# Padding two experts a transfer, an earlier split of the first weights, and four early scatter columns in an attention and mixture-of-experts kernel

## The chip, the cores and the metric

The kernel runs on one core of a Trainium2 chip. The time is the device time of one execution in microseconds (us), from launch to end. A core has a matrix engine (PE), a vector engine (DVE), a scalar engine (ACT), a general engine (POOL) and a sequencer that only starts transfers and waits (SP). Transfers that SP starts go to one queue, those that POOL starts to another; both are served by the same 16 DMA engines.

## What is computed

One transformer layer in fp32 over 8 batches of 256 tokens with 256 features (2048 tokens):

```python
x = x + attention(layernorm(x))      # 16 heads of 16, causal, with biases
h = layernorm(x)                     # 2048 x 256
probs = softmax(h @ gate_w.T)        # 64 experts
topk_w, topk_idx = top_k(probs, 8)
for e in range(64):                  # w13: 2 x 128 x 256, w2: 256 x 128
    o = (silu(h @ w13[e,:128].T) * (h @ w13[e,128:].T)) @ w2[e].T
    out += combine[:, e, None] * o   # combine is 0 where e was not chosen
x = x + out
```

## The kernel before

**Regions in DRAM.** Each token goes to 8 of 64 experts. The DRAM tensor `routed` has one region of `REG` = 2176 rows an expert; a row has `RW` = 352 floats (1,408 bytes): the token's 256 features, its 64 probabilities and 64 short integers that say where its results go. An expert reads the first `CAP` = 320 rows of its region, whatever its load. So these rows are first filled with padding (zeros, and an index that makes the store skip them): `fill`, L295, sends 112 partitions x 3 rows (336 rows, 462 KB) of the SBUF tile `pad_rows` for each expert, 64 transfers in all, on SP's queue. The results of experts go to the DRAM tensor `pairs`, one row for each token and choice.

**Attention.** `batches` runs ten steps of eight score pairs: step b works on the scores of batch b, on projections of batch b+1, the output projection of batch b-1, and the routing of batch b-2. Queries and keys are split in a rounded and a remaining part, written to DRAM (`parts_out`, L306) and read back in another layout (`stacks`, L314), half a batch (four pairs) at a time. SP's program is one ordered list: `fill` of 8 experts, `parts_out(0)`, both halves of `stacks(0)`, and then, after each score pair (`s0_done`), a fill of two experts; after pair 4 `parts_out(b+1)` and `stacks(b+1, 0)` stand ahead of that fill, after pair 8 `stacks(b+1, 1)`. The fills end in step 3. The first score product of a half (L563) waits for its stacks.

**Scatter.** POOL waits for all fills (L445), then sends the rows of each batch to their experts by 16 indirect transfers (`scatter`, L452: 8 columns k, two tiles of 128 tokens each) as soon as `routable(b)` has probabilities and slots (DVE L1087, L1103, L1107). Slots are sorted so that column 7 has the lowest chosen expert: expert e needs columns 7, 6, ... 7-e of all batches. For the last two batches POOL first sends the columns 7 to 2 of batch 6, then those of batch 7 (`EARLY` = 6), then column 1 and column 0 of both (L484), and then the results of experts 0, 1, ... (`send`, L459).

**Experts.** `rows_in` (L359) on SP loads an expert's rows once its column is done: L366 for experts 0 to 3, L381 for 4 to 7, L382 also for a buffer. PE transposes them (`turn`, L703), ACT rounds them (`xhi`, L872), DVE makes the rest (`xlo`, L1169); weights likewise (`whi` L877, `wlo` L1174). PE's order in step n of `expert` is: `turn` of expert n+1, gate and up products of n, output product of n-1 (L700). ACT scales the output (`osb`, L901). POOL sends it: two transfers an expert (L463), and for every second expert a third that has the last 64 rows of both (L470). DVE may write the indices `tok` (L1199) of expert n only when the sends of expert n-4 from the same buffers have landed, and every later step of DVE is behind that. Before the loop ACT and DVE run `x_out(0, 0)`, `w_out(0, 0)`, `w_out(0, 1)`.

After the last send SP reads `pairs` back in 16 tiles, and DVE adds them up.

Of the kernel before, what the change touches and what calls it, by code (L numbers as in the profile page):

```python
# [8 lines left out]
NE, TOPK, INTER = 64, 8, 128  # L9
P = 128  # L10
# [6 lines left out]
CAPT = 3  # L17
HALF_P = P // 2
CAP = 2 * P + HALF_P
FILL_P, FILL_T = 112, 3  # L20
REG = T + P
PRC = D
RW = D + NE + NE // 2
# [10 lines left out]
MAX_OVER = 115  # L34
STACK_DMAS = 16 * 6
HALF = PAIRS // 2
FIRST_FILLS, STEP_FILLS = 8, 2
EARLY = 6
VALUES_AT = 4
LOOP_B = (2, 6)  # L40

# [4 lines left out]
def program(nc, x, wq, wk, wv, wo, bqk, bv, bo, gate, experts, consts, y):  # L46
# [4 lines left out]
    routed = nc.dram_tensor("routed", [NE * REG, RW], fp32, kind="Internal").ap()  # L51
# [6 lines left out]
    with ctx:  # L58
        def sb(name, shape, dt=fp32):
            return ctx.enter_context(nc.sbuf_tensor(name, shape, dt))  # L60

        def sem(name):
            return ctx.enter_context(nc.semaphore(name))
# [20 lines left out]
        pad_rows = sb("pad_rows", [P, FILL_T, RW])  # L84
# [113 lines left out]
        prefill_done, ranks_ready = sem("prefill_done"), sem("ranks_ready")  # L198
# [26 lines left out]
        def carry_wait(eng):  # L225


            eng.sem_inc(s_held, 1)
# [46 lines left out]
        def unit(b, s):  # L275
            return b * PAIRS + s
# [7 lines left out]
        def _(sp):  # L284
# [9 lines left out]

            def fill(first, n):  # L295

                with sp.Fori(first, first + n) as e:
                    sp.dma_start(routed[bass.ds(e * REG, FILL_P * FILL_T), :].rearrange("(p t) d -> p (t d)", p=FILL_P),
                                 pad_rows[0:FILL_P, :, :].rearrange("p t d -> p (t d)")).then_inc(prefill_done, 16)

            def held(s, value):
                wait(sp, s, value)
# [3 lines left out]
            def parts_out(b):  # L306

                held( stacks_in[1], b * STACK_DMAS)
                for i in range(2):
                    held( qkl_ready[i], b + 1)  # L310
                    sp.dma_start(parts[i].rearrange("v c p t -> p v c t"),
                                 qkp[i][:, :, :].bitcast(fp32).rearrange("p v (c t) -> p v c t", c=DC)).then_inc(qk_out[i], 16)
# [22 lines left out]
            parts_out(0)  # L335
            stacks(0, 0)
            stacks(0, 1)
            filled, peeled = FIRST_FILLS, 0
            while filled < NE:
                for s in range(1, PAIRS + 1):  # L340
                    sp.wait_ge(s0_done, unit(peeled, s))
                    if s == PAIRS // 2:
                        parts_out(peeled + 1)
                        stacks(peeled + 1, 0)
                    if s == PAIRS:
                        stacks(peeled + 1, 1)
                    if filled < NE:
                        fill(filled, STEP_FILLS)
                        filled += STEP_FILLS
                peeled += 1  # L350
            with sp.Fori(peeled, NB - 1) as b:
                parts_out(b + 1)
# [42 lines left out]
            with sp.If(total > 0):  # L395
                with sp.Fori(0, total) as t:
                    row = sp.value_load(over_table[bass.ds(t, 1), 0:1], min_val=0, max_val=NE * REG - P)
                    e = sp.value_load(over_table[bass.ds(t, 1), 1:2], min_val=0, max_val=NE - 1)
# [33 lines left out]
        @block.gpsimd  # L432
        def _(pool):
            pool.memset(qs[:, :, :, :].bitcast(fp32).rearrange("p r s t -> p (r s t)"), 0.0).then_inc(s_empty, 1)
            for i, (part, whole) in enumerate(zip(split, raw)):
                pool.wait_ge(ws_rounded, i + 1)
                pool.tensor_tensor(part[1][:, :, :], whole[:, :, :], part[0][:, :, :].bitcast(fp32), ALU.subtract)\
                    .then_inc(ws_split, 1)
            pool.wait_ge(bias_ready, 1)
            pool.wait_ge(s_x0, 16)  # L440
            pool.wait_ge(s_xrest, 16)
            for b in range(NB):
                pool.tensor_tensor(xb[:, b * QT:b * QT + QT, :], xall[:, b * QT:b * QT + QT, :],
                                   bos[:, :].unsqueeze(1).broadcast_to([P, QT, D]), ALU.add).then_inc(xb_ready, 1)
            pool.wait_ge(prefill_done, 16 * NE)  # L445

            def routable(b):
                pool.wait_ge(rowx_ready, b + 1)
                pool.wait_ge(probs_ready, b + 1)
                pool.wait_ge(slots_ready, b + 1)  # L450

            def scatter(b, ks):  # L452
                for k in ks:
                    for t in range(b * QT, (b + 1) * QT):
                        pool.indirect_dma_start(  # L455
                            out=routed, out_offset=bass.IndirectOffsetOnAxis(ap=slots[:, t, k:k + 1], axis=0),
                            in_=rows[:, t, :], in_offset=None).then_inc(scattered[k], 16)

            def send(q, k):  # L459
                pool.wait_ge(oa_out, q * 4 + k + 1)  # L460
                carry_wait(pool)
                for j in range(2):
                    pool.indirect_dma_start(  # L463
                        out=pairs, out_offset=bass.IndirectOffsetOnAxis(ap=tok[k][:, j:j + 1], axis=0),
                        in_=osb[k][:, j, :], in_offset=None, bounds_check=T * TOPK - 1,
                        oob_is_err=False).then_inc(sent[k], 16)
                if k % 2 == 1:
                    pool.wait_ge(ob_out, q * 4 + k + 1)
                    carry_wait(pool)
                    pool.indirect_dma_start(  # L470
                        out=pairs, out_offset=bass.IndirectOffsetOnAxis(ap=tok_two[k // 2][:, 0:1], axis=0),
                        in_=osb_two[k // 2][:, :], in_offset=None, bounds_check=T * TOPK - 1,
                        oob_is_err=False).then_inc(sent_two[k // 2], 16)


            order = list(reversed(range(TOPK)))
            for b in range(NB - 2):
                routable(b)
                scatter(b, order)
            routable(NB - 2)  # L480
            scatter(NB - 2, order[:EARLY])
            routable(NB - 1)
            scatter(NB - 1, order[:EARLY])
            for i, k in enumerate(order[EARLY:]):  # L484
                for b in range(NB - 2, NB):
                    scatter(b, [k])
                if i > 0:
                    send(0, i - 1)
            for k in range(TOPK - EARLY - 1, 4):
                send(0, k)  # L490
            with pool.Fori(1, NE // 4) as q:
                for k in range(4):
                    send(q, k)
            pool.wait_ge(ov_stored, 16)
            total = pool.value_load(over_table[0:1, 3:4], min_val=0, max_val=MAX_OVER)
            with pool.If(total > 0):
                with pool.Fori(0, total) as t:
                    pool.wait_ge(v_osb, t + 1)
                    carry_wait(pool)
                    pool.indirect_dma_start(  # L500
                        out=pairs, out_offset=bass.IndirectOffsetOnAxis(ap=tok[0][:, 0:1], axis=0),
                        in_=osb[0][:, 0, :], in_offset=None, bounds_check=T * TOPK - 1,
                        oob_is_err=False).then_inc(v_sent, 16)
# [267 lines left out]
        def _(act):  # L771
# [95 lines left out]
            def x_out(q, k):  # L867

                for c in range(DC):
                    act.wait_ge(tx_ps[c], q * 4 + k + 1)  # L870
                    wait(act, u_ps, q * 4 + (k - 1))
                    act.copy(xhi[k % 2][:, c, :], ps_tx[c][:, used(k)]).then_inc(xh_ready[c], 1)  # L872

            def w_out(q, k):
                act.wait_ge(w_in[k], (q + 1) * 16)
                wait(act, ob_ps, q * 4 + (k - 3))
                act.copy(whi[k][:, :], wexp[k][:, :]).then_inc(wh_ready, 1)  # L877

            x_out(0, 0)
            w_out(0, 0)  # L880
            w_out(0, 1)

            def expert(q, k, n):
                e = q * 4 + k
# [31 lines left out]
        def _(dve):  # L916
# [248 lines left out]
            def x_out(q, k):  # L1165

                for c in range(DC):
                    dve.wait_ge(xh_ready[c], q * 4 + k + 1)
                    dve.tensor_tensor(xlo[k % 2][:, c, :], ps_tx[c][:, used(k)], xhi[k % 2][:, c, :].bitcast(fp32),  # L1169
                                      ALU.subtract).then_inc(xl_ready[c], 1)  # L1170

            def w_out(q, k):
                dve.wait_ge(wh_ready, q * 4 + k + 1)
                dve.tensor_tensor(wlo[k][:, :], wexp[k][:, :], whi[k][:, :].bitcast(fp32),  # L1174
                                  ALU.subtract).then_inc(wl_ready, 1)

            x_out(0, 0)
            w_out(0, 0)
            w_out(0, 1)

            def expert(q, k, n):
                e = q * 4 + k
# [31 lines left out]
            with dve.If(total > 0):  # L1214
                with dve.Fori(0, total) as t:
                    e = dve.value_load(over_table[bass.ds(t, 1), 1:2], min_val=0, max_val=NE - 1)
# [70 lines left out]
```

## Time and profile before

| | us |
|---|---|
| median of 3 runs | 652.46 (649.91 to 656.49) |
| the profiled execution | 651.79 |
| its span, first to last instruction | 649.9 |
| PE busy | 465.5 (72%) |
| DVE busy | 468.1 (72%) |
| ACT busy | 379.6 (58%) |
| POOL busy | 328.1 (50%) |
| granted PE clock, mean | 0.863 of full speed |
| DMA | 173.00 MB, mean 266 GB/s |

The profile is of one execution. The span is the time on the core from the first to the last instruction; the 1.9 us between it and the execution's time lie around it. The busy share of an engine is a mean over three unlike stages: attention (to about 311 us), experts (about 324 to 586 us), and the sum of the results (to the end). POOL's busy time for an indirect transfer leaves out a pause of some 0.3 us between two of them, so that a POOL that never waits shows about 78% busy.

### The profile page before, as it was taken

The page shows a single profiled execution, that of the slowest core. Times are in us where ns is not written, and L with a number is a line of the kernel's source. Part 1 is how long each engine was busy: PE and PEld are TensorE (multiplying, and loading weights), DVE is VectorE, ACT ScalarE, POOL GpSimd, SP SyncE. Part 2 cuts the span into 40 slices and gives each one's busy share as a digit, 9 for nine tenths or more (in the row PEclk, how much of TensorE's full clock was granted, in tenths as well). Part 3 has the DMA queues.
Part 4 walks back from the last instruction along what each step waited for, and adds up shares of the span by engine and source line. Part 5 has one row for each costly group of instructions (what it writes and reads, how often), then busy time and mean ns, then how long its engine had stood idle before and what let it go on. Part 6 is the DMA issues. An engine that isn't in the chain of part 4 may idle for free.

```text
span 649.9 us, 13669 instructions
## 1 busy us (share of the span) xinstructions
PE 465.5 (72%) x3577; PEld 425.3 (65%) x3577; DVE 468.1 (72%) x1334; ACT 379.6 (58%) x1159; POOL 328.1 (50%) x305
## 2 busy tenths in 40 slices
PE   1487969687788798864086999999999989971000
PEld 1476858575677676752076999899989989960000
DVE  4345667657488877675675889899888879852777
ACT  2256758656577787661075777787777768730000
POOL 4230000000377777757777677877777667871000
PEclk9867889879698998897579999999999989985555
DMA  8878889889775767554498989999998879935995
GB/s 271 303 249 284 292 264 313 281 290 328 236 259 212 263 220 268 196 174 169 172 299 258 284 282 294 293 300 296 303 301 277 283 244 296 289 130 216 374 369 215
DMA packets 70978, 173.00 MB, mean 266 GB/s; under 512 B 12917, under 2 KB 30741, under 8 KB 68896
## 3 DMA queue, kind: packets, MB, share of 16 engines
q1 hardware_dynamic: 55024, 132.73, 63.1%
q0 software_dynamic: 15920, 39.88, 16.1%
q8 instruction: 14, 0.23, 0.2%
q14 instruction: 20, 0.16, 0.1%
HBM read 91.75 MB, written 85.12 MB: 272 GB/s over the span
## 4 chain that ended last, share of the span: by engine, by line
issue 18%; POOL 15%; DMA 11%; DVE 8%; PE 6%; ACT 3%; POOLq 1%; DVEq 1%; SPq 0%; ACTq 0%
POOL pairs L463 10%; DMA pairs<-osb_two,tok_two 5%; DMA rows<-pairs 4%; POOL routed L455 3%; DMA xall<-pairs 2%; ACT pr L818 2%; POOL pairs L470 1%; PE bank L700 1%; PE bank L550 1%; DVE nm L1028 1%; DVE xlo L1169 1%; PE bank L594 1%; DVE rows L1232 1%; DVE osb_two L1207 1%; ACT osb L901 0%
## 5 line engine op out<-in xcount | busy, mean ns | idle before, releaser
L455 POOL DMA_INDIRECT routed<-rows,slots x128 | 127.3, 994 | 177.8 <-DMA routed<-pad_rows 134.5
L463 POOL DMA_INDIRECT pairs<-osb,tok x128 | 146.6, 1146 | 50.1 <-issue 40.7
L818 ACT ACTIVATE pr<-bank,nm 128x256 f32<-128x256 f32 (+1 forms) x256 | 104.1, 418 | 79.1 <-DVE nm L1028 76.6
L1028 DVE TENSOR_REDUCE nm<-bank 128x2 f32<-128x512 f32 x64 | 44.1, 690 | 64.9 <-PE bank L569 64.1
L700 PE MATMUL bank<-xhi,whi 128*128 128x320 f32 x256 | 85.6, 334 | 0.0
L700 PE MATMUL bank<-xlo,whi 128*128 128x320 f32 x256 | 80.1, 313 | 0.0
L700 PE MATMUL bank<-xhi,wlo 128*128 128x320 f32 x256 | 80.1, 313 | 0.0
L710 PE MATMUL bank<-cst,xt 128*128 128x128 f32 x384 | 55.5, 282 | 31.8 <-DMA xt<-routed 17.9
L710 PEld LDWEIGHTS bank<-cst,xt 128*128 128x128 f32 x384 | 43.4, 145 | 37.9 <-issue 19.2
L1169 DVE TENSOR_TENSOR xlo<-bank,xhi 128x320 fp32r<-128x320 f32 x128 | 56.5, 480 | 7.9 <-ACT xhi L872 6.7
L1174 DVE TENSOR_TENSOR wlo<-wexp,whi 128x768 fp32r<-128x768 f32 x64 | 60.6, 948 | 0.2 <-ACT whi L877 0.2
L895 ACT CAST hhi<-hT 128x320 fp32r<-128x320 f32 x64 | 29.4, 460 | 53.3 <-DVE hT L1188 53.3
L872 ACT CAST xhi<-bank 128x320 fp32r<-128x320 f32 x128 | 48.4, 435 | 17.8 <-PE bank L710 17.6
L700 PE MATMUL bank<-whi,hhi 128*128 128x256 f32 x192 | 54.6, 284 | 0.6 <-DVE hlo L1192 0.6
L700 PE MATMUL bank<-whi,hlo 128*128 128x256 f32 x192 | 54.5, 284 | 0.0
L700 PE MATMUL bank<-wlo,hhi 128*128 128x256 f32 x192 | 54.3, 283 | 0.0
L901 ACT ACTIVATE osb<-bank,wgt 128x256 f32<-128x256 f32 x128 | 53.4, 468 | 0.9 <-PE bank L700 0.9
L877 ACT CAST whi<-wexp 128x768 fp32r<-128x768 f32 x64 | 53.8, 842 | 0.0
L567 PE MATMUL bank<-k_stack,q_stack 128*128 128x128 f32 x128 | 29.5, 317 | 33.1 <-ACT pr L818 32.0
L579 PE MATMUL bank<-cst,pr 128*128 128x128 f32 x256 | 52.0, 299 | 0.8 <-ACT pr L818 0.6
L818 ACT ACTIVATION_READ_ACCUMULATOR pr<-bank,nm 128x1 f32 x256 | 51.7, 202 | 0.0
L563 PE MATMUL bank<-k_stack,q_stack 128*128 128x256 f32 x128 | 33.5, 346 | 23.7 <-DMA k_stack<-parts 23.7
(172 smaller groups left out, 1294.9 us busy)
## 6 DMA issues: line engine op xcount, KB each, us to landing
routed<-pad_rows SPq DMA_DIRECT2D x64, 462.0 KB, 5.5
wexp<-experts_dram SPq DMA_DIRECT2D x65, 384.0 KB, 3.5
xt<-routed SPq DMA_DIRECT2D x64, 352.0 KB, 3.5
q_stack<-parts SPq DMA_DIRECT2D x64, 128.0 KB
k_stack<-parts SPq DMA_DIRECT2D x32, 256.0 KB
xall<-pairs SPq DMA_DIRECT2D x8, 1024.0 KB, 7.0
rows<-pairs SPq DMA_DIRECT2D x8, 1024.0 KB, 7.3
xt<-routed SPq DMA_DIRECT2D x64, 88.0 KB, 4.1
```

Of the source, the lines that this page charges most:

```text
L455: pool.indirect_dma_start(out=routed, out_offset=bass.IndirectOffsetOnAxis(ap=slots[:, t, k:k + 1], axis=0), in_=rows[:, t, :], in_offset= ...
L463: pool.indirect_dma_start(out=pairs, out_offset=bass.IndirectOffsetOnAxis(ap=tok[k][:, j:j + 1], axis=0), in_=osb[k][:, j, :], in_offset=N ...
L579: pe.transpose(ps_t[h][:, (1 + kt) * P:(2 + kt) * P], pr1[s % 2][:, h, kt * P:(kt + 1) * P], ident)
L700: last = pe.matmul(dst, a, b, start=(c == i == j == 0), stop=(c == chunks - 1 and i == 1))
L710: last = pe.transpose(ps_tx[c][:, tile_cols(k, j)], xt[k][:, j, c * P:(c + 1) * P], ident)
L818: last = act.activation(dst[s % 2][:, h, :], src[:, h * n:(h + 1) * n], ACT.Exp, bias=nm[:, s % 2, maxima + h:maxima + h + 1], scale=1.0, ...
L872: act.copy(xhi[k % 2][:, c, :], ps_tx[c][:, used(k)]).then_inc(xh_ready[c], 1)
L877: act.copy(whi[k][:, :], wexp[k][:, :]).then_inc(wh_ready, 1)
L901: last = act.activation(osb[kk][:, j, :], ps_oa[kk % 2][:, j * D:(j + 1) * D], ACT.Copy, scale=wgt[kk][:, j:j + 1])
L1028: dve.reduce_max(nm[:, s % 2, 0:2], ps_s1[s % 2][:, :].rearrange("p (h k) -> p h k", h=2), axis=AX.X, negate=True).then_inc(nm1_ready, 1)
L1169: dve.tensor_tensor(xlo[k % 2][:, c, :], ps_tx[c][:, used(k)], xhi[k % 2][:, c, :].bitcast(fp32), ALU.subtract).then_inc(xl_ready[c], 1)
L1174: dve.tensor_tensor(wlo[k][:, :], wexp[k][:, :], whi[k][:, :].bitcast(fp32), ALU.subtract).then_inc(wl_ready, 1)
```

## The change

Four edits. (1) `fill` covers the 320 rows of two experts in one transfer, from all 128 partitions of a `pad_rows` of 5 rows a partition: 32 transfers of 880 KB instead of 64 of 462 KB. In DRAM it walks 64 blocks of 5 rows, and for each block both experts. (2) The order on SP: 4 transfers (8 experts) first as before; 2 more (4 experts) right behind the stacks of batch 0, without a wait; then one (2 experts) after each score pair. 26 instead of 28 of these remain, so the last comes after pair 2 of step 3, not after pair 4. (3) `EARLY` is 4: batches 6 and 7 send columns 7 to 4 first; then columns 3, 2, 1, 0 of both follow, with the sends of expert 0, 1 and 2 behind columns 2, 1 and 0. (4) ACT and DVE split the weights of experts 0 and 1 ahead of the rows of expert 0.

```diff
-FILL_P, FILL_T = 112, 3
+FILL_T = 2 * CAP // P
...
-FIRST_FILLS, STEP_FILLS = 8, 2
-EARLY = 6
+FIRST_FILLS, MORE_FILLS = 4, 2
+EARLY = 4
...
             def fill(first, n):
 
-                with sp.Fori(first, first + n) as e:
-                    sp.dma_start(routed[bass.ds(e * REG, FILL_P * FILL_T), :].rearrange("(p t) d -> p (t d)", p=FILL_P),
-                                 pad_rows[0:FILL_P, :, :].rearrange("p t d -> p (t d)")).then_inc(prefill_done, 16)
+                regions = routed.rearrange("(e r) d -> e r d", r=REG)
+                with sp.Fori(first, first + n) as pair:
+                    two = regions[bass.ds(pair * 2, 2), 0:CAP, :]
+                    sp.dma_start(two.rearrange("e (a t) d -> a e (t d)", t=FILL_T),
+                                 pad_rows[:, :, :].rearrange("p t d -> p (t d)")).then_inc(prefill_done, 16)
...
             stacks(0, 1)
-            filled, peeled = FIRST_FILLS, 0
-            while filled < NE:
+            fill(FIRST_FILLS, MORE_FILLS)
+            filled, peeled = FIRST_FILLS + MORE_FILLS, 0
+            while filled < NE // 2:
...
-                    if filled < NE:
-                        fill(filled, STEP_FILLS)
-                        filled += STEP_FILLS
+                    if filled < NE // 2:
+                        fill(filled, 1)
+                        filled += 1
...
-            pool.wait_ge(prefill_done, 16 * NE)
+            pool.wait_ge(prefill_done, 16 * (NE // 2))
...
-            x_out(0, 0)
             w_out(0, 0)
             w_out(0, 1)
+            x_out(0, 0)
```

The last hunk stands twice, once on ACT and once on DVE.

## Rows read from the trace of the kernel before

**Rows 1.** The page: its first line, and the shares of the chain that ended last
```profile
span 649.9 us, 13669 instructions
...
POOL pairs L463 10%; DMA pairs<-osb_two,tok_two 5%; DMA rows<-pairs 4%; POOL routed L455 3%; DMA xall<-pairs 2%; ACT pr L818 2%; POOL pairs L470 1%; PE bank L700 1%; PE bank L550 1%; DVE nm L1028 1%; DVE xlo L1169 1%; PE bank L594 1%; DVE rows L1232 1%; DVE osb_two L1207 1%; ACT osb L901 0%
```

**Rows 2.** Timeline of SP, 30 to 175 us: start, duration, line, operation, tiles, count
```profile
35.46 10.62 SPq L298 DMA_DIRECT2D routed<-pad_rows  x6
...
47.78 0.40 SPq L311 DMA_DIRECT2D parts<-q_parts  x1
...
108.97 10.63 SPq L298 DMA_DIRECT2D routed<-pad_rows  x8
...
125.55 2.47 SPq L325 DMA_DIRECT2D q_stack<-parts  x4
...
146.20 9.89 SPq L298 DMA_DIRECT2D routed<-pad_rows  x8
```

**Rows 3.** Waits of PE, 30 to 180 us: total, times, longest; two from its timeline
```profile
PE bank L563 <- DMA k_stack<-parts: 23.7, 5, 8.6
...
33.67 0.77 PE L563 MATMUL bank<-k_stack,q_stack 128*128 128x256 f32 x2 [8.55 <-DMA k_stack<-parts]
...
169.20 0.79 PE L563 MATMUL bank<-k_stack,q_stack 128*128 128x256 f32 x2 [4.32 <-DMA k_stack<-parts]
```

**Rows 4.** Windows: length, busy of PE, PEld, DVE, ACT, POOL, clock, DMA share, GB/s
```profile
37.00:46.00 9.00, 7.79 (x40) 7.27 (x41) 4.16 (x10) 5.20 (x20) 1.09 (x1) 0.57 0.69 223
...
110.00:119.00 9.00, 8.53 (x80) 6.74 (x78) 7.86 (x26) 6.48 (x27) 0.00 (x0) 1.00 0.97 327
...
617.00:624.00 7.00, 0.00 (x0) 0.00 (x0) 5.19 (x9) 0.00 (x0) 0.00 (x0) 0.50 1.01 396
```

**Rows 5.** Timeline of DVE, 284 to 315 us: last step of routing, batches 6 and 7
```profile
299.73 0.41 DVE L1107 TENSOR_SCALAR rows<-rank_in,cst 128x64 int16<-128x64 f32 x2
...
311.39 0.59 DVE L1107 TENSOR_SCALAR rows<-rank_in,cst 128x64 int16<-128x64 f32 x2
```

**Rows 6.** Timeline of POOL, 270 to 365 us: start, duration, in brackets the idle before
```profile
300.91 0.96 POOL L455 DMA_INDIRECT routed<-rows,slots  x1 [0.99 <-issue]
...
316.29 0.96 POOL L455 DMA_INDIRECT routed<-rows,slots  x1 [0.30 <-issue]
...
342.16 0.96 POOL L455 DMA_INDIRECT routed<-rows,slots  x1 [0.30 <-issue]
...
349.00 0.99 POOL L470 DMA_INDIRECT pairs<-osb_two,tok_two  x1 [0.30 <-issue]
...
358.38 0.98 POOL L463 DMA_INDIRECT pairs<-osb,tok  x1 [1.56 <-ACT osb L901]
...
362.93 0.98 POOL L463 DMA_INDIRECT pairs<-osb,tok  x1 [2.28 <-issue]
```

**Rows 7.** Waits of POOL, 345 to 580 us: total, times, longest
```profile
POOL pairs L463 <- ACT osb L901: 7.9, 5, 2.1
```

**Rows 8.** Timelines of SP, PE and ACT, 320 to 348 us
```profile
320.09 0.33 SPq L361 DMA_DIRECT2D xt<-routed  x1
...
324.35 1.51 PE L710 MATMUL bank<-cst,xt 128*128 128x128 f32 x6 [13.11 <-DMA xt<-routed]
...
332.20 0.82 PE L710 MATMUL bank<-cst,xt 128*128 128x128 f32 x6
...
336.02 0.83 ACT L901 ACTIVATE osb<-bank,wgt 128x256 f32<-128x256 f32 x2
...
347.98 0.33 SPq L361 DMA_DIRECT2D xt<-routed  x1
```

**Rows 9.** Timelines of DVE and PE, 326 to 330 us: before the first expert product
```profile
327.09 1.83 DVE L1174 TENSOR_TENSOR wlo<-wexp,whi 128x768 fp32r<-128x768 f32 x2 [0.24 <-ACT whi L877]
...
328.22 1.54 PE L710 MATMUL bank<-cst,xt 128*128 128x128 f32 x6 [2.35 <-DMA xt<-routed]
```

More of the change, by code:

```diff
@@ L1175, in w_out @@
                                   ALU.subtract).then_inc(wl_ready, 1)
-            x_out(0, 0)
             w_out(0, 0)
             w_out(0, 1)
+            x_out(0, 0)
             def expert(q, k, n):
```

## The prediction

> **What bounds the kernel now.** I read the page first, then the timelines of SP and POOL, the waits of PE, and windows over the stretches that these pointed to. The page gives a span of 649.9 us and a chain in which POOL's sends (L463, 10%), its scatters (3%) and the landing of its sends (5%) are the largest named parts [rows 1]. No engine is the bound throughout; there are three stretches with three limits.
>
> *Fill stretch, 35 to 172 us.* SP is one ordered list, and here it never gets ahead: eight fills take 10.63 us, 1.33 us an expert [rows 2]. The DMA engines are 0.97 busy [rows 4], so SP is held back by the queue in front of it. What comes late is the stack load behind the fills: PE's score product waited for it 23.7 us in five times; without the first (8.55 us, the start of batch 0) that leaves 15.1 us in batches 2, 3 and 4, the last of them 4.32 us before batch 4 [rows 3]. These 15.1 us are the most that better fills can give back in attention.
>
> *Attention without fills, to 311 us.* PE, ACT and DVE pass score pairs around; stacks arrive in time. POOL has caught up with its scatters before it ends: it begins batch 6 at 300.91, 0.77 us after the last routing step of batch 6 ended (299.73 + 0.41) [rows 5, 6]. So what attention gains arrives in full at the hand-over to the experts.
>
> *Experts.* From 363 us on POOL sends without a pause except for 7.9 us in five waits on ACT, the first of which lies just before that [rows 7]. PE isn't the bound: it could do an expert faster than POOL's 2.5 transfers. So the end is the moment at which POOL gets through its list, and each us that POOL stands idle from 300 us on is added to the time. The last 60 us (adding up `pairs`) do not change.
>
> **Edit 1, the fills.** What it removes: 64 issues become 32, 336 rows an expert become 320 (462 KB to 440 KB, minus 4.8%), and a contiguous run grows from 3 rows (4,224 bytes) to 5 (7,040). Its cost per expert is not in the trace, so it is bounded from both sides. If the fill stretch is limited by bytes alone, 1.33 x 0.952 = 1.265 us. For the effect of the longer run I have two rows: 327 GB/s at a share of 0.97, that is 337 at full share, with mostly runs of 4,224 bytes; and 396 GB/s at a share of 1.01, 392, with 8,192 bytes (reads of `pairs`, 1 MB transfers) [rows 4]. A fixed part per run that fits both gives some 380 GB/s for 7,040 bytes, hence 1.33 x 0.952 x 337/380 = 1.12 us. The second row is of reads and without other traffic, so I take a value between, 1.20 us: 0.13 less an expert. At the far end, if all the tail of today's transfers went away too, 1.08.
>
> A sentence apart on a rule: the Trainium skill (DMA: Bandwidth & Descriptors, Specifications) gives about 358 GB/s as what HBM lets one core have. By that limit the longer runs would win nothing beyond bytes, and the cost would be about 1.26 us. The reads at 396 GB/s [rows 4] are above it, but no row here shows writes above it.
>
> The larger `pad_rows` makes DVE's first memset two thirds longer, well under 1 us, while SP is still issuing loads and PE waits for biases: nothing.
>
> **Edit 2, the order.** Four experts move from the end of the fills to 35 us. There the DMA engines are only 0.69 busy [rows 4] and six fills end at 46.1 [rows 2], so ten experts at 1.20 us from about 36.5 (when the stacks of batch 0 have landed) end at 48.5 to 49. `parts_out(1)` stands at 47.78 now [rows 2] and is late by some 1 us. What it takes away lies in step 3: six experts' fills after pairs 1 to 3 and the two before become six in all.
>
> The sum for attention, at 1.20: 32 experts between `parts_out(1)` and the stacks of batch 3 (issued 125.55 [rows 2]) give 32 x 0.13 = 4.2, less 1.0, so batch 3 starts 3.2 earlier. The eight behind them give 1.0. The group of eight at 146.20 becomes six: 8 x 1.33 - 6 x 1.20 = 3.4 [rows 2]. The stacks of batch 4 are 7.6 earlier. PE can follow: the 3.2 and its wait of 4.32 before batch 4 [rows 3] are 7.5 already, and a short wait within batch 3 comes on top. **Attention: -7.6.** At 1.265 the same sum is 2.1 - 1.0 + 0.5 + 3.0 = 4.6; at 1.08 it is 8.0 - 0 + 2.0 + 4.2 = 14, and I keep 13 of it.
>
> The fills end with the group that now starts at 146.20 [rows 2], and so does POOL's wait for them. That is worth nothing: POOL has caught up by batch 5 anyway.
>
> **Edit 3, EARLY = 4.** Times here are before the 7.6 is taken off. POOL reaches batch 7 after 8 scatters of batch 6 instead of 12. One took (316.29 - 300.91)/12 = 1.28 us [rows 6]: it arrives at 300.91 + 10.3 = 311.2, but batch 7 is routable at 311.98, plus the 0.77 that POOL took for batch 6: 312.8 [rows 5]. So batch 7 begins 3.5 us earlier, and expert 0's rows and output with it; but POOL, which is the bound, has 5.1 us of scatters more behind it and has lost 1.6.
>
> From there to the third send (L470) of experts 0 and 1 there are 24 instructions before and after the change: 349.00 - 316.29 = 32.7, 1.36 each [rows 6]. After: 312.8 + 32.7 = 345.5. Then this send and column 0, whose last scatter starts at 345.5 + 4 x 1.36 = 351, against 342.16 [rows 6]. Expert 7 needs that column. From that scatter to SP's load were 347.98 - 342.16 = 5.8 us, from a load to PE's transposes 324.35 - 320.09 = 4.3 [rows 6, 8]: PE turns expert 7 at 361. Behind that turn on PE stands the output of expert 5: from a turn to the end of the scaling of the expert two back took 336.85 - 332.20 = 4.65 [rows 8], and POOL's lag 0.8, so expert 5's send starts at 366.5 to 367. Before it started at 362.93 [rows 6]. **Hand-over: +4.** From both sides: if POOL found no wait after 312.8, the 1.6 lost less the 3.2 that it stood idle for now before 363 (1.56 and 2.28 in place of 0.30 [rows 6]) give -1.6, say -2; if the landings take 1.5 us longer, +5.5. What is queued behind POOL's wait is all later sends, and so DVE's `tok`, the transposes and the end.
>
> **Edit 4, weights first.** DVE has the rest of both weights at 328.9, and PE starts the second transposes at 328.22, 1.54 us long, because expert 1's rows land then [rows 9]. The first product stands behind these on PE. So the split is hidden by the rows of expert 1, and moving it gives nothing; without that cover it would be worth up to its own 1.8 us. It costs nothing either: ACT and DVE stand idle ahead of these rows.
>
> **Sum.** 651.8 (649.9 span and 1.9 around it) - 7.6 + 4 + 0 = 648.2 for the profiled execution. It lay 0.7 under the median of 652.46, so against the runs: 648.9.
>
> **The rivals.**
>
> *A, both effects better.* Fills at 1.12 or less and no new wait on POOL. For it: in fill stretches DMA moved only 337 GB/s while as busy. Against: column 0 has 5 us more in front of it by the program's own order. -11 to -13 and -2 to 0 give 638 to 642.
>
> A rule apart: the Trainium skill (DMA: Bandwidth & Descriptors, The descriptor swizzle) has the engines of a 128-partition transfer write one port each. By it 112 partitions, 7 an engine, would share ports and 128 would not, which leads to the far end, 1.08; no row here shows ports.
>
> *B, the fills stay at the limit of bytes.* Attention gives 4.6 and the hand-over takes 4 to 5.5: 652 to 653.4, no change. For it: writes above 340 GB/s are nowhere in the trace.
>
> *C, the other side: the pair transfer is slower.* It has an outer walk of 64 blocks in DRAM against 128 partitions in SBUF, and jumps between two regions; if this costs the transfer its even spread over 16 engines, the fill an expert rises. The place is SP's list from 35 to 150 us. 40 experts and the last six count in full: at a price p attention changes by 40 x (p - 1.33) + 1 + 6 x p - 10.6. From 1.43 us on that is +3, and with the hand-over the whole is over 1% slower; at twice today's price it is +60, and the time 716. Against it: the stack loads have an outer walk half as long as their partitions too, and land on time beside fills.
>
> **How the numbers follow.** Forecast (647 to 650.5) 0.45, A 0.2, B 0.25, C 0.1. The range takes in A's upper half and B and ends at 657, 1.5 in 10 being left out below 640 and in C: 640 to 657. About 1% (6.5 us) is what a measurement of this kernel tells from no change. Faster by over 1% means under 646: A, and some of the forecast's lower edge, 0.32. Slower: C nearly alone, 0.09. Within: 0.59.
>
> **What would show it.** Fill issues: 32 of 880 KB, 2.4 us each in SP's timeline. PE's waits for `k_stack` at 15.1 now should be near 8, that before batch 4 gone. The first scatter between 150 and 155 us. POOL: a wait of some 2 us before batch 7, and one of 4 to 5 us before the send of expert 5; expert 7's rows as the late load. The prediction is wrong if the fills cost under 1.12 or over 1.27 us an expert, or if POOL shows no wait after column 0.

## The result: 2.9% faster, and the profile after

| | before | after |
|---|---|---|
| median of the runs | 652.46 us (5 runs, 649.91 to 656.49) | 633.55 us (5 runs, 631.18 to 639.30) |
| ratio | | 0.971, 95% interval 0.966 to 0.976 |
| profiled execution | 651.79, span 649.9 | 639.30, span 637.5 |
| batch 7's last routing step ends | 311.98 | 294.12 |
| PE's waits for stacks, 30 to 180 us | 23.7 in 5 | 8.2 in 1 |

Medians are of all executions; ratios and their intervals leave out those that took over 1.5% longer than the fastest of the same kernel. I forecast 648.9 and a range from 640 to 657. The kernel gained 18.9 us by the medians, and its median lies 6.5 us below the range. The profiled execution of the changed kernel is the slowest of its five runs: it shows only 12.5 us of gain. The same was seen on two more chips (639.95 and 639.00 profiled, 633.0 and 634.0 median), so what stands in its trace has to be held against the plain runs at each step.

Attention first. The waits of PE in the changed kernel, 30 to 180 us (total, times, longest):

```profile
PE bank L570 <- ACT pr L821: 20.9, 18, 2.1
PE bank L566 <- DMA k_stack<-parts: 8.2, 1, 8.2
```

L566 is L563 of before. One wait is left, that for the first stacks of batch 0. The 15.1 us in batches 2 to 4 [rows 3] are gone altogether, where I expected half of them to stay. The windows of the changed kernel over the fills (length, busy of PE, PEld, DVE, ACT, POOL, clock, DMA share, GB/s):

```profile
37.00:46.00 9.00, 8.32 (x48) 7.86 (x46) 4.82 (x10) 5.57 (x22) 0.20 (x1) 0.62 0.93 384
...
60.00:80.00 20.00, 17.07 (x155) 15.18 (x153) 13.55 (x28) 16.05 (x61) 0.00 (x0) 1.00 0.98 371
```

379 GB/s at full share (371/0.98), and 413 (384/0.93) in the first window, against 337 [rows 4]. The timeline of SP in the changed kernel shows what this makes of its list:

```profile
85.05 4.38 SPq L300 DMA_DIRECT2D routed<-pad_rows  x4
89.68 5.96 SPq L327 DMA_DIRECT2D q_stack<-parts  x4
...
97.05 4.70 SPq L300 DMA_DIRECT2D routed<-pad_rows  x4
103.82 0.37 SPq L313 DMA_DIRECT2D parts<-q_parts  x1
...
111.57 2.48 SPq L327 DMA_DIRECT2D q_stack<-parts  x4
...
115.43 4.30 SPq L300 DMA_DIRECT2D routed<-pad_rows  x4
...
127.13 3.71 SPq L300 DMA_DIRECT2D routed<-pad_rows  x3
```

Four transfers are eight experts. The 4.38 us are the time in which SP hands them over, not the time in which they move: 3.6 MB in 4.38 us would be over twice the rate of the windows. Part of the rest falls on the stacks behind them (5.96 us for four loads, against 2.48 at 111.57). So two whole groups are compared, the same groups of fills with the stacks between. In the changed kernel they take 16.7 us (85.05 to 101.75), before 26.4 (93.24 to 119.60, the end of the group at 108.97 [rows 2]). From SP's timeline before:

```profile
93.24 10.64 SPq L298 DMA_DIRECT2D routed<-pad_rows  x8
```

After the fills that end at 101.75 SP now stands idle for 2 us until `parts_out` can go. The stacks of batch 3 are issued at 111.57 instead of 125.55 [rows 2]: a lead of 14 us where I had 3.2. At the hand-over (DVE's timeline, last routing step of batches 6 and 7) attention is 17.7 us earlier (293.71 for 311.39 [rows 5]):

```profile
282.04 0.41 DVE L1110 TENSOR_SCALAR rows<-rank_in,cst 128x64 int16<-128x64 f32 x2
...
293.71 0.41 DVE L1110 TENSOR_SCALAR rows<-rank_in,cst 128x64 int16<-128x64 f32 x2
```

Then the hand-over, POOL's timeline (in brackets the idle before):

```profile
283.22 0.96 POOL L458 DMA_INDIRECT routed<-rows,slots  x1 [1.97 <-issue]
...
294.89 0.96 POOL L458 DMA_INDIRECT routed<-rows,slots  x1 [1.85 <-DVE rows L1110]
...
327.02 0.98 POOL L473 DMA_INDIRECT pairs<-osb_two,tok_two  x1 [0.30 <-issue]
...
332.11 0.96 POOL L458 DMA_INDIRECT routed<-rows,slots  x1 [0.30 <-issue]
...
347.36 0.99 POOL L466 DMA_INDIRECT pairs<-osb,tok  x1 [5.21 <-issue]
```

and from PE's timeline the transposes of expert 7:

```profile
339.69 1.51 PE L713 MATMUL bank<-cst,xt 128*128 128x128 f32 x6 [4.34 <-DMA xt<-routed]
```

These are the rows that edit 3 was said to give, in this one execution. POOL waits 1.85 us for batch 7 (said: some 2). The shared send starts 32.1 us after batch 7's first scatter (said: 32.7), the last scatter of column 0 at 37.2 (said: 38), PE turns expert 7 at 44.8 (said: 48), having waited for its rows, and POOL stands idle 5.21 us before the send of expert 5 (said: 4 to 5). That send is 15.6 us earlier than before (347.36 for 362.93 [rows 6]), so 2.1 us of the 17.7 are lost there, and by the end of the span 5.3 (the spans differ by 12.4). Two more traces of the same kernel do not repeat the wait before the send of expert 5: it is 1.97 and 4.00 us there. So one trace can't give its size; all traces together are compared below.

### The profile page after: what moved, and what is told of

It is laid out like the page before. It is cut to its first block, busy times and chain, and to the rows that moved or that the text cites. A ratio compares the mean times of both kernels' runs of the same rounds, so it can differ in the third digit from the quotient of the medians.

```text
span 637.5 us, 13457 instructions
## 1 busy us (share of the span) xinstructions
PE 463.9 (73%) x3577; PEld 425.0 (67%) x3577; DVE 466.3 (73%) x1334; ACT 379.9 (60%) x1159; POOL 327.2 (51%) x305
## 4 chain that ended last, share of the span: by engine, by line
issue 20%; POOL 14%; DMA 12%; DVE 8%; PE 6%; ACT 3%; POOLq 1%; DVEq 1%; SPq 0%; ACTq 0%
POOL pairs L466 9%; DMA pairs<-osb_two,tok_two 4%; DMA rows<-pairs 4%; POOL routed L458 3%; DMA xall<-pairs 2%; ACT pr L821 2%; POOL pairs L473 1%; PE bank L703 1%; PE bank L553 1%; DMA xt<-routed 1%; DVE nm L1031 1%; DVE xlo L1172 1%; PE bank L597 1%; ACT osb L904 1%; DVE rows L1235 1%
## 5 line engine op out<-in xcount | busy, mean ns | idle before, releaser
L458 POOL DMA_INDIRECT routed<-rows,slots x128 | 125.1, 977 | 164.2 <-DMA routed<-pad_rows 101.2
L466 POOL DMA_INDIRECT pairs<-osb,tok x128 | 149.5, 1168 | 53.2 <-issue 45.6
L570 PEld LDWEIGHTS bank<-k_stack,q_stack 128*128 128x128 f32 x128 | 22.0, 214 | 45.1 <-ACT pr L821 44.6
```

The costliest lines, as they stand in the source:

```text
L458: pool.indirect_dma_start(out=routed, out_offset=bass.IndirectOffsetOnAxis(ap=slots[:, t, k:k + 1], axis=0), in_=rows[:, t, :], in_offset= ...
L466: pool.indirect_dma_start(out=pairs, out_offset=bass.IndirectOffsetOnAxis(ap=tok[k][:, j:j + 1], axis=0), in_=osb[k][:, j, :], in_offset=N ...
L570: pe.matmul(ps_s0[:, h * P:(h + 1) * P], qs[:, h, s, 0:P], ks[:, s, 0:P], start=(h == 0), stop=False)
```

## Experiments

Two theories to tell apart on the gain: the transfer itself got cheaper than I took it for, or the new order of the fills does more than I thought. Then, if it is the transfer, why: the partitions that it reads from, the length of its runs, or its size. And on edit 3: a cost of some 4 us, or a gain of the 3.5 us by which expert 0 starts earlier.

### The transfer or the order

**The pair transfers alone.** The kernel before with edit 1 only.

```diff
-FIRST_FILLS, STEP_FILLS = 8, 2
+FIRST_FILLS, STEP_FILLS = 4, 1
...
-                    sp.dma_start(routed[bass.ds(e * REG, FILL_P * FILL_T), :].rearrange("(p t) d -> p (t d)", p=FILL_P),
-                                 pad_rows[0:FILL_P, :, :].rearrange("p t d -> p (t d)")).then_inc(prefill_done, 16)
+                    two = regions[bass.ds(pair * 2, 2), 0:CAP, :]
+                    sp.dma_start(two.rearrange("e (a t) d -> a e (t d)", t=FILL_T),
+                                 pad_rows[:, :, :].rearrange("p t d -> p (t d)")).then_inc(prefill_done, 16)
```

> The kernel before with the pair transfers alone: 8 experts first, then 2 after each score pair, EARLY 6, rows before weights. Theory (the transfer itself runs near 26 bytes per ns on each engine, 1.09 us an expert): nearly all of the 15.1 us that PE waited for stacks go, 14 to 18 us faster than before, about 636. Rival (the order does most, the transfer gives only its 5% of bytes): 3 to 5 us faster, about 648, with some 10 us of waits for k_stack left.

Measured: 632.57 us, ratio 0.972 (0.967 to 0.978). Waits of PE, 30 to 180 us:

```profile
PE bank L565 <- DMA k_stack<-parts: 9.3, 2, 8.9
```

0.4 us of the 15.1 are left, with the old order (the 8.9 is the start of batch 0). Edit 1 alone gives all that the change gives. The changed kernel on the same chip:

> The changed kernel once more, on the chip of the next three runs, as their reference. Its ratio to the kernel before was 0.971 with an interval from 0.966 to 0.976, so about 633 us if the kernel before takes 652 here. Both theories expect the same of it.

Measured: 633.02 us, ratio 0.971 (0.966 to 0.976).

**The order alone.**

```diff
-            filled, peeled = FIRST_FILLS, 0
+            fill(FIRST_FILLS, 4)
+            filled, peeled = FIRST_FILLS + 4, 0
```

> The kernel before with the new order of the fills alone: the old transfers of 112 partitions, 8 experts first, 4 more right behind the stacks of batch 0, then 2 after each score pair. Theory (the price of a transfer is the cause, the order hardly matters): 0 to 3 us faster than before, and some 12 us of waits for k_stack left in batches 2 to 4. Rival (the idle DMA engines at 37 to 46 us are worth as much as the transfers): 6 us faster or more.

Measured: 653.59 us, ratio 1.0046 (1.0004 to 1.0088): not faster but slightly slower, so my 0 to 3 us of gain were a miss, and the rival's 6 us more so. From SP's timeline, and the waits of PE from 30 us on (to 180):

```profile
35.64 14.28 SPq L298 DMA_DIRECT2D routed<-pad_rows  x10
...
60.78 10.41 SPq L298 DMA_DIRECT2D routed<-pad_rows  x8
```

```profile
PE bank L564 <- DMA k_stack<-parts: 33.7, 7, 11.4
```

Ten old fills end at 49.9, not before 47.78, when `parts_out(1)` stood [rows 2]; the stacks of batch 1 are late at once. The waits are 33.7 for 23.7 us [rows 3], but 11.4 of them lie before batch 0, where the order has not acted yet (8.55 before); the others grow by 7 us, from 15.1 to 22.3. The idle share of the DMA engines at 37 to 46 us was no room for four more experts at the old price. It is room at the new one.

### Why the transfer is cheaper

**Pairs from 112 partitions.** The changed kernel, two experts a transfer, but with the partitions and runs of before.

```diff
-FILL_T = 2 * CAP // P
+FILL_T = 3
...
-                    two = regions[bass.ds(pair * 2, 2), 0:CAP, :]
+                    two = regions[bass.ds(pair * 2, 2), 0:112 * FILL_T, :]
...
-                                 pad_rows[:, :, :].rearrange("p t d -> p (t d)")).then_inc(prefill_done, 16)
+                                 pad_rows[0:112, :, :].rearrange("p t d -> p (t d)").unsqueeze(1).broadcast_to([112, 2, FILL_T * RW])).then_inc(prefill_done, 16)
```

> The changed kernel, its pair transfers made of 112 partitions x 3 rows for each of the two experts (runs of 4,224 bytes, 924 KB a transfer, the same source rows read for both). Theory P (the partitions decide: 112 over 16 engines do not spread evenly over the ways out of SBUF) and theory L (the length of the run decides) both expect the old price, 1.3 us an expert, and 645 to 652 us. Theory T (half as many and twice as large transfers decide): 1.12 us, 633 to 637.

Measured: 660.07 us, ratio 1.012 (1.003 to 1.021), slower than any of the three theories said. Half as many and twice as large transfers of this shape do not help (theory T is out). From its windows and PE's waits over the whole stretch:

```profile
80.00:120.00 40.00, 31.39 (x259) 27.38 (x258) 25.59 (x78) 26.08 (x104) 0.00 (x0) 0.87 0.90 301
```

```profile
PE bank L566 <- DMA k_stack<-parts: 28.8, 4, 11.5
```

334 GB/s at full share (301/0.90), the rate of before.

**128 partitions with the old runs.** One expert a transfer, 3 rows a partition.

```diff
-FILL_T = 2 * CAP // P
+FILL_T = 3
-FIRST_FILLS, MORE_FILLS = 4, 2
+FIRST_FILLS, MORE_FILLS = 8, 4
...
+                    sp.dma_start(routed[bass.ds(e * REG, 128 * FILL_T), :].rearrange("(p t) d -> p (t d)", p=128),
+                                 pad_rows[:, :, :].rearrange("p t d -> p (t d)")).then_inc(prefill_done, 16)
```

> The changed kernel with one expert a transfer from 128 partitions x 3 rows: 384 rows, 528 KB, 20% more bytes than the pair transfers and 14% more than before, in runs of 4,224 bytes as before. Theory P: the delays of the runs go away, some 395 GB/s in the fill stretches, 1.37 us an expert, 645 to 652. Theory L: the rate stays at 340 GB/s, 1.58 us an expert, 658 to 668.

Measured: 648.07 us, ratio 0.997 (0.992 to 1.002), with 14% more bytes than before. Its window:

```profile
60.00:80.00 20.00, 17.33 (x132) 15.29 (x132) 11.73 (x26) 15.42 (x60) 0.00 (x0) 0.83 0.99 383
```

The run is still 4,224 bytes, the transfer still holds one expert, and the rate is 387 GB/s (383/0.99). So the length of the run isn't what sets the rate. Against the run with the order alone, which differs in these 16 partitions (and in edits 3 and 4), it is 5.5 us faster while it moves more.

**64 runs from the lower half, and from every second partition.** Both move the 320 rows of one expert in 64 runs of 7,040 bytes. They are otherwise the changed kernel (new order, EARLY = 4), with 64 transfers. Only the source differs:

```diff
-                                 pad_rows[0:64, :, :].rearrange("p t d -> p (t d)")).then_inc(prefill_done, 16)
+                                 pad_rows[0:P:2, :, :].rearrange("p t d -> p (t d)")).then_inc(prefill_done, 16)
```

> The changed kernel with one expert a transfer of 64 runs of 7,040 bytes, all from partitions 0 to 63. Theory P in its strict form (a group of partitions has a way out of limited rate, and the lower 64 have half of these ways): the rate in fill stretches falls towards 215 GB/s, up to 2.1 us an expert, 660 to 690 us. Theory L (length of run only): as the changed kernel, 631 to 636, at 64 transfers instead of 32.

> As the run with 64 runs of 7,040 bytes, one expert a transfer, but from every second partition of all 128 instead of the lower 64. Theory P (the ways out of SBUF): the rate comes back, 0.98 of 400 GB/s or so in the fill stretches, 631 to 640 us. Rival (64 runs or the half number of rows an engine is what made it slow): stays near 700.

Measured: lower half 701.93 us, ratio 1.080 (1.072 to 1.088), slower than the 660 to 690 that I expected; every second 639.88, ratio 0.979 (0.972 to 0.986), as expected, though some 6 us above the changed kernel on the same chip (633.99), a difference that no run explains. Windows of the first, the upper one with fills alone, and of the second:

```profile
50.00:60.00 10.00, 8.08 (x56) 7.65 (x54) 5.21 (x11) 7.90 (x32) 0.00 (x0) 0.83 0.99 209
60.00:80.00 20.00, 13.29 (x127) 10.73 (x127) 11.01 (x34) 11.24 (x47) 0.00 (x0) 0.74 0.87 225
```

```profile
60.00:80.00 20.00, 18.69 (x145) 16.76 (x146) 12.40 (x26) 15.15 (x56) 0.00 (x0) 0.83 0.97 371
```

Same bytes, same runs, same program, same window: 225 GB/s and 371, and 209 where only fills move. What decides is which partitions a transfer reads at a time. The trace also has each packet's own time. This is taken over all packets of the fills:

```
fills' packets (one run each)        count    median ns   mean ns   within 3% of the median
before, 112 partitions, 4,224 B      7,168       164         197            0.77
pairs from 112, 4,224 B              7,168       164         199            0.73
128 partitions, 4,224 B              8,192       164         167            0.88
changed kernel, 128, 7,040 B         4,096       267         277            0.88
64, every second, 7,040 B            4,096       267         273            0.87
64, the lower half, 7,040 B          4,096       544         512            0.59
```

With 112 partitions about one packet in four takes over 3% longer than the median, and one in six over 30% longer, at either size of transfer. With 128 those over 30% are 2 in a hundred with short runs and 3 with long ones. From the lower half most packets take twice as long (544 for 267). By these, an engine spends 7 x 197 = 1,380 ns on an expert before and 8 x 277 / 2 = 1,110 after. Of the 270 ns some 210 are delays (7 x 197 less 7 x 167) and the rest the 4.8% fewer bytes.

For the lower half this is what the port rule beside rival A leads to. The Trainium skill (SBUF — State Buffer, Door 1: The DMA port swizzle) has the 128 partitions behind 16 ports, four neighbours and the four 32 further on to a port, partitions 0 to 63 on eight of them and 64 to 127 on the others. The Trainium skill (DMA: Bandwidth & Descriptors, Specifications) gives 435 GB/s for all 16, so an estimate for eight ports is half of it, some 217 GB/s; the window with fills alone from the lower half shows 209 at a share of 0.99. The same section of the Trainium skill gives a limit of about 358 GB/s for HBM; it was not seen here: 379 to 387 GB/s at full share in stretches that mostly write.

For 112 neighbouring partitions the delays are measured. That they come from engines meeting at a port is argued: no view shows a single engine or port.

### The hand-over

**EARLY back at 6 in the changed kernel**, on two chips, beside the changed kernel each time.

```diff
-EARLY = 4
+EARLY = 6
```

> The changed kernel with EARLY back at 6, so only the order of the last scatters differs. Theory (the hand-over costs about 4 us because column 0 comes last on POOL and expert 7's rows wait for it): 3 to 6 us faster than the changed kernel, and the 5.21 us that POOL idled before the second send of the second four experts shrinks to 2 to 3. Rival (expert 0 starting 3.5 us earlier is what counts): 3 to 4 us slower.

> The changed kernel with EARLY back at 6 again, beside the changed kernel on one chip, since the first pair left 2.5 us within the measurement's own spread. Theory: 2 to 6 us faster than the changed kernel. Rival: no difference or slower.

> The changed kernel again, as the reference of the run with EARLY back at 6 on the same chip. Both theories expect a ratio of 0.971 to the kernel before.

Measured: 630.53 us, ratio 0.9685 (0.964 to 0.973), beside 633.02 and 0.971; and 630.76, ratio 0.9674 (0.962 to 0.973), beside 633.99 and 0.9706 (0.966 to 0.975). Twice the same direction, 2.5 and 3.2 us by the medians, but each pair's intervals overlap. The profiled spans are further apart: 625.3 and 628.8 with 6, against 637.5, 638.1 and 637.2 with 4. But not all of that is this edit's. Of the 12.2 us between 625.3 and 637.5, 2.9 are there when batch 7's last routing step starts (290.84 and 293.71), before POOL's new order can cost anything, and 3.5 come after the last send, while `pairs` is added up. POOL's and PE's timelines of the first of the two:

```profile
338.07 0.98 POOL L466 DMA_INDIRECT pairs<-osb,tok  x1 [1.41 <-ACT osb L904]
...
341.68 0.99 POOL L466 DMA_INDIRECT pairs<-osb,tok  x1 [0.30 <-issue]
```

```profile
328.45 0.85 PE L713 MATMUL bank<-cst,xt 128*128 128x128 f32 x6
335.73 0.85 PE L713 MATMUL bank<-cst,xt 128*128 128x128 f32 x6 [3.59 <-DVE xlo L1172]
```

With 6, the turn of expert 7 (335.73) waits for DVE, as before the change, not for its rows. It is 4 us earlier, but only 1.1 when both are counted from batch 7's last routing step. POOL stands idle 1.41 us before the send of expert 4 and, beyond its usual pause, not at all before that of expert 5 (341.68), which with 4 started at 347.36 after 5.21 us of idleness. The second run with 6 does not repeat this: it has 3.11 us before the send of expert 5:

```profile
344.37 0.98 POOL L466 DMA_INDIRECT pairs<-osb,tok  x1 [3.11 <-issue]
```

The rival (a loss of 3 to 4 us when it is undone) is out.

**EARLY = 4 in the kernel before**, the reverse of this edit.

> The kernel before with EARLY = 4 alone. Theory (column 0 last on POOL, expert 7's rows wait for it): 2 to 6 us slower than before, with a wait of 4 to 5 us on POOL before the first send of the sixth expert. Rival (an earlier expert 0 counts): 3 to 4 us faster.

Measured: 655.32 us, ratio 0.9995 (0.995 to 1.004). Its profiled span is 654.2, 4.3 above that of before. POOL and PE:

```profile
364.89 0.98 POOL L463 DMA_INDIRECT pairs<-osb,tok  x1 [2.16 <-issue]
```

```profile
359.28 0.85 PE L710 MATMUL bank<-cst,xt 128*128 128x128 f32 x6 [3.41 <-DMA xt<-routed]
```

Expert 7 waits for its rows here too. POOL stands idle 2.16 us before the send of expert 5, not 4 to 5. That send is 2 us later than in before (362.93 [rows 6]), but so is all of attention (batch 7's last routing step starts at 313.72 for 311.39 [rows 5]): counted from there it is 0.4 us earlier. In plain runs the ratio shows nothing, and its interval allows up to 2.4 us of cost and 3.1 of gain. It rests on six of the twelve executions; the medians of all, 655.32 and 653.26, are 2.1 us apart, at the lower edge of what I expected.

**All traces together.** Each has the start of batch 7's last routing step as a common zero:

```
us from batch 7's last routing step    to the send of expert 5   idle before it   to the last send
EARLY = 6, five traces                 50.8 to 53.3, mean 51.8   0.3 to 3.4       277.2 to 280.0, mean 278.5
EARLY = 4, nine traces                 51.0 to 53.9, mean 52.5   2.0 to 5.2       279.4 to 285.6, mean 281.9
```

The late load that edit 3 was said to give is there: in all fourteen traces expert 7's turn waits for its rows with 4 and for DVE with 6. But at the send of expert 5 this is worth only 0.6 us, less than the spread between traces of one kernel. By the last send 3.4 us are lost, most of them after expert 5, by a way that the runs do not show. So EARLY = 4 brings nothing; its cost is some 3.4 us in the traces, 2.5 to 3.2 in two pairs of plain runs, and 0 to 2 in a third. Why the profiled executions of the changed kernel are 5 to 7 us over its medians stays open. It isn't EARLY = 4 as such: the run with 128 partitions and old runs and the one with every second partition also have EARLY = 4, and their profiled executions, 644.82 and 639.46, lie below their medians.

**Rows first.** The changed kernel with edit 4 undone.

```diff
-            w_out(0, 0)
-            w_out(0, 1)
-            x_out(0, 0)
+            x_out(0, 0)
+            w_out(0, 0)
+            w_out(0, 1)
```

> The changed kernel with the rows of expert 0 split ahead of the weights again. Theory (the split is hidden by the load of expert 1's rows): no difference, within 1 us. Rival (the weights stand on the path to the first product): 1.8 us slower, and the first product starts that much later after the transposes of expert 0.

Measured: 634.83 us, ratio 0.9728 (0.9685 to 0.9771) beside 0.9708: no difference that can be told, although the medians (634.83 and 633.02) are 1.8 us apart, which is what the rival said. The traces speak against the rival. In this run's trace PE starts the second transposes at 305.38 and the first product at 306.57; in the changed kernel 306.63 and 307.82. Both are 1.19 us apart, in both the product stands behind expert 1's transposes. DVE's split of the second weights ends at 305.95, 0.6 us before that product.

```profile
305.38 1.54 PE L713 MATMUL bank<-cst,xt 128*128 128x128 f32 x6 [2.48 <-DMA xt<-routed]
306.57 0.61 PE L703 MATMUL bank<-xhi,whi 128*128 128x320 f32 x1
...
304.12 1.83 DVE L1177 TENSOR_TENSOR wlo<-wexp,whi 128x768 fp32r<-128x768 f32 x2 [0.24 <-ACT whi L880]
```

**A version that beats both** comes out of this: the changed kernel with EARLY = 6, 630.5 and 630.8 us. It beats the kernel before clearly (0.967 to 0.969) and the changed one by 2.5 to 3.2 us, which is at the edge of what can be told.

## Why the prediction was wrong

*What bounds the kernel*: right. The fill stretch was held by SP's list, POOL sets the end of the experts, and what attention gained (17.7 us at the last routing step) reached POOL in full: batch 7's first scatter follows that step by 1.2 us.

*Edit 1, the price*: the step that failed first. I took 1.20 us an expert between 1.12 and 1.265, because I read the 327 against the 396 GB/s as an effect of the length of the runs and then halved it for caution. By the packets it is 1.11, just under the 1.12 that I had named as a sign of being wrong. The mechanism was another: 112 partitions against 128. I had it as the far end, 1.08, on the word of a rule, and gave rival A 0.2. The run with 128 partitions and the old runs shows that the length does nothing for the rate. A look at the tile's 112 partitions, one more thing in which the fills differed from the well-running reads of `pairs`, would have been worth more than the fit.

*Edit 1 and 2, the sum for attention*: mis-sized a second time. With 1.11 my formula gives 40 x (1.11 - 1.33) + 1 + 6 x 1.11 - 10.6 = -11.7, not -17.7. It charged four early experts 1 us that they did not cost at the new price. It also left out that batch 0 starts 1.3 us earlier (32.34 for 33.67 [rows 3]), which can't be ascribed to an edit, as the same instruction starts between 32.3 and 35.1 us in all runs but that of the lower half. Above all it took everything else in SP's cycle, stacks and parts, as fixed. But they stood in the same slow queue. In the run with 128 partitions and old runs an engine's time for an expert is nearly unchanged (8 x 167 = 1,340 ns for 1,380), and still PE's waits fall from 33.7 to 19.3 us against the order alone, and without those before batch 0 from 22.3 to 8.4:

```profile
PE bank L564 <- DMA k_stack<-parts: 19.3, 4, 10.9
```

That the stacks land when the slowest engine of an uneven transfer lets them through would fit this. So would the times from issue to landing, here of the run with pairs from 112 partitions and of the changed kernel, 30% more for 5% more bytes:

```profile
routed<-pad_rows SPq DMA_DIRECT2D x32, 924.0 KB, 10.0
routed<-pad_rows SPq DMA_DIRECT2D x32, 880.0 KB, 7.7
```

The views do not show single engines, so it is argued and not shown. Another part could be that an expert is now 64 packets in SP's queue instead of 112; but the run with 128 packets an expert lost its waits as well, so this can't be all of it. The 15.1 us of waits [rows 3] were the right number to look at, and I discounted them by half. They were not even the most that could be gained, as I had called them: batch 7's last routing step is 17.3 to 22.0 us earlier than before in the seven traces with pair transfers from 128 partitions. What gives the 2 to 7 us on top stays open.

*Edit 2, the order*: I counted 3.4 us less 1.0 for it. Alone it costs 0.5%. On top of the pair transfers nothing can be told: with EARLY = 6 in both, 632.57 us without edits 2 and 4 and 630.53 with them, the intervals overlapping.

*The range* ended at 640 because I let A's lower half fall out, and even A (638) stopped short of 633.5: its attention term was capped at 13.

*Edit 3*: the sign held, and the cost of 2.5 to 3.4 us (0 to 2 in the kernel before) is near the +4. But the step that led to the 4 failed. It put the whole loss before the send of expert 5; it fitted the first trace within 1 to 3 us, and over all traces only 0.6 us are lost there. That the total comes out near is in part luck.

*Edit 4*: nothing that can be told, and the traces show the reason given. The first scatter, which I expected at 150 to 155 us, came at 138.4; as said, that is worth nothing.

*Rival B* (bytes alone) and *rival C* (the pair slower through its outer walk of 64 blocks) are out: with the walk of 64 against 128 partitions a packet's mean is 277 ns, within 4% of the median.

## What to carry to other kernels

A transfer's partitions are a parameter like its bytes. In this kernel 128, or 64 spread over all of them, ran well, and 112 and the lower 64 did not; a count that was chosen only to make the rows come out even is worth a second look. Where one engine's waits for a shared queue are added up in the trace and the queue is about to run better, the whole sum is a fair first estimate of the gain, and taking less needs a reason. A reordering into idle share should be tried at the price that the transfers have at that moment. And a wait of some us in one trace says little about an edit until a second trace of the same kernel shows it too.

## What was not expected of the hardware

- Fills from partitions 0 to 63 run at 209 GB/s (share 0.99), with 544 ns (median) for a packet of 7,040 bytes; the same bytes in the same runs from every second partition run at 371 GB/s (share 0.97), with 267 ns.
- From 112 neighbouring partitions about one packet in four is delayed (mean 197 ns, median 164), in transfers of 462 KB as of 924 KB; from 128 the mean is 167.
- Writes of padding reach 379 to 387 GB/s at full DMA share, as fast as the reads at the end of the kernel (392).
- The profiled execution of the changed kernel was 5 to 7 us over the median of its runs on each of three chips; that of the kernel before was 0.7 under its own, and that of the changed kernel with EARLY = 6 was 3.4 and 0.2 under.
